# Group loads and record stores in pieces per tile, and tile loads issued by GpSimd instead of SyncE

### What is the reference?

```python
def step(state, inp):
    q_t, k_t, v_t, a_t, b_t = inp
    pred = jnp.einsum('bhde,bhd->bhe', state, k_t)
    error = v_t - pred
    update = jnp.einsum('bhe,bhd->bhde', b_t[..., None] * error, k_t)
    state = a_t[..., None, None] * state + update
    out = jnp.einsum('bhde,bhd->bhe', state, q_t)
    return (state, out)
```

### What does the change do?

The group load of the third and the fourth group is made in eight pieces, one per tile; the attention store of a group in four pieces and the inverse store in two, one per tile. The two loads of each tile are issued by GpSimd, behind its multiplies of the same iteration, instead of by SyncE. LEAD stays 5 and the number of buffers 4.

```diff
--- before.py
+++ after.py
@@ -1123,6 +1123,18 @@
                 sp.dma_start(ab[:].rearrange("p t h -> p (t h)"),
                              d["ab"].rearrange("(c t) n -> c (t n)", t=C)[rows]).then_inc(s["kk_in"], 16)
 
+            def load_rows(g, n):
+
+                if n == 0:
+                    sp.wait_ge(s["kk_free"], g)
+                rows = slice(g * P, (g + 1) * P)
+                sp.dma_start(kk_qk[:, :, 2 * n:2 * n + 2].rearrange("p a t h i -> p a (t h i)"),
+                             d["gram"].rearrange("c (b a r) f -> (c b) a (r f)", b=B, a=2)
+                             [rows, :, 2 * n * H * C:(2 * n + 2) * H * C]).then_inc(s["kk_in"], 16)
+                if n == C // 2 - 1:
+                    sp.dma_start(ab[:].rearrange("p t h -> p (t h)"),
+                                 d["ab"].rearrange("(c t) n -> c (t n)", t=C)[rows]).then_inc(s["kk_in"], 16)
+
             def load_end(g):
                 sp.wait_ge(s["end_out"], 16 * (g + 1))
                 if g >= 2:
@@ -1130,20 +1142,6 @@
                 for q in range(NQ):
                     sp.dma_start(end_decay[q * QUAD:q * QUAD + HD, g % 2],
                                  d["end"][q, g * GROUP:(g + 1) * GROUP].partition_broadcast(HD)).then_inc(s[f"end{g % 2}"], 16)
-
-            def load(t):
-                if t.j % GROUP == 0:
-                    sp.wait_ge(s["att_out"], 16 * (t.j // GROUP + 1))
-                    sp.wait_ge(s["inv_out"], 16 * (t.j // GROUP + 1))
-                at_least(sp, s["kv"], t.j - 3)
-                at_least(sp, s["kd"], t.j - 3)
-                at_least(sp, s["tbd"], t.j - 3)
-                at_least(sp, s["kab_v"], t.j - 3)
-                at_least(sp, s["kab_s"], t.j - 3)
-                at_least(sp, s["gq"], t.j - 3)
-                sp.dma_start(qkv_in[:, t.p4:t.p4 + 1].rearrange("p a n h e -> p a (n h e)"),
-                             tok_t[:, tile_rows(t), 0:3 * D]).then_inc(s[f"in{t.p4}"], 16)
-                sp.dma_start(rec_in[:, t.p4:t.p4 + 1], rec_t[:, tile_rows(t)]).then_inc(s[f"in{t.p4}"], 16)
 
             def spread_y(t):
                 sp.wait_ge(s["ysb"], t.j + 1)
@@ -1167,13 +1165,13 @@
                                  ).then_inc(s[f"out{u}"], 16)
 
             def iteration(t):
-                sk.do(load, t.plus(LEAD))
                 if t.j + LEAD < TILES and (t.j + LEAD) % GROUP == 0:
                     load_end((t.j + LEAD) // GROUP)
                 sk.do(store, t.plus(-1))
                 sk.do(spread_y, t.plus(2))
-                if t.j % GROUP == 2 and t.j // GROUP + 2 < GROUPS:
-                    load_group(t.j // GROUP + 2)
+                g, part = (t.j + LEAD) // GROUP + 2, (t.j + LEAD) % GROUP
+                if g < GROUPS and 6 <= part < 6 + C // 2:
+                    load_rows(g, part - 6)
 
             load_group(0)
             load_group(1)
@@ -1309,22 +1307,26 @@
                 act.wait_ge(s["biased"], g + 1)
                 act.activation(gates[:], ab[:], ACT.Sigmoid).then_inc(s["gates"], 1)
 
-            def store_att(g):
+            def store_att(g, first, end):
+
                 act.wait_ge(s["att_ready"], g + 1)
                 rec = d["rec"].rearrange("r (j n) -> r j n", j=C)[g * P:(g + 1) * P]
-                act.dma_start(rec[:, :, H * C:REC], record[:, :, H * C:REC]).then_inc(s["att_out"], 16)
-                act.dma_start(d["end"].rearrange("q c (b m) -> c b q m", b=B)[g * GROUP:(g + 1) * GROUP]
-                              .rearrange("c b q m -> (c b) q m"),
-                              chunk_end[:].rearrange("p (q m) -> p q m", q=NQ)).then_inc(s["end_out"], 16)
-
-            def store_inv(g):
+                act.dma_start(rec[:, first:end, H * C:REC], record[:, first:end, H * C:REC]).then_inc(s["att_out"], 16)
+                if first == 0:
+                    act.dma_start(d["end"].rearrange("q c (b m) -> c b q m", b=B)[g * GROUP:(g + 1) * GROUP]
+                                  .rearrange("c b q m -> (c b) q m"),
+                                  chunk_end[:].rearrange("p (q m) -> p q m", q=NQ)).then_inc(s["end_out"], 16)
+
+            def store_inv(g, first, end):
                 act.wait_ge(s["inv_ready"], g + 1)
                 rec = d["rec"].rearrange("r (j n) -> r j n", j=C)[g * P:(g + 1) * P]
-                act.dma_start(rec[:, :, 0:H * C], record[:, :, 0:H * C]).then_inc(s["inv_out"], 16)
+                act.dma_start(rec[:, first:end, 0:H * C], record[:, first:end, 0:H * C]).then_inc(s["inv_out"], 16)
 
             gate_values(0)
-            store_att(0)
-            store_inv(0)
+            for n in range(4):
+                store_att(0, n * 4, n * 4 + 4)
+            for n in range(2):
+                store_inv(0, n * 8, n * 8 + 8)
 
             def iteration(t):
                 sk.do(lambda u: copy_s(u, 0), t)
@@ -1338,10 +1340,10 @@
                 g, part = (t.j + LEAD) // GROUP + 1, (t.j + LEAD) % GROUP
                 if g < GROUPS and part == 0:
                     gate_values(g)
-                if g < GROUPS and part == 6:
-                    store_att(g)
-                if g < GROUPS and part == PARTS:
-                    store_inv(g)
+                if g < GROUPS and 6 <= part < 10:
+                    store_att(g, (part - 6) * 4, (part - 6) * 4 + 4)
+                if g < GROUPS and PARTS <= part < PARTS + 2:
+                    store_inv(g, (part - PARTS) * 8, (part - PARTS) * 8 + 8)
 
             sk.run(iteration, FIRST, PEEL, END)
 
@@ -1417,7 +1419,7 @@
                 return a.unsqueeze(2).broadcast_to([P, H, t])
 
             def begin(g):
-                dve.wait_ge(s["kk_in"], 32 * (g + 1))
+                dve.wait_ge(s["kk_in"], 32 * (g + 1) if g < 2 else 64 + 16 * (C // 2 + 1) * (g - 1))
                 dve.wait_ge(s["inverse"], done[0])
                 dve.tensor_tensor(ab[:], ab[:], ab_bias[:].unsqueeze(1).broadcast_to([P, C, 2 * H]),
                                   ALU.add).then_inc(s["biased"], 1)
@@ -1428,7 +1430,7 @@
                 if first == 0:
                     dve.wait_ge(s["gates"], g + 1)
                     if g > 0:
-                        dve.wait_ge(s["att_out"], 16 * g)
+                        dve.wait_ge(s["att_out"], 64 * g)
                         dve.wait_ge(s["end_out"], 16 * g)
                     step(dve.tensor_scalar(neg_b[:], beta, -1.0, None, ALU.mult))
                     row_done[0] = done[0]
@@ -1456,7 +1458,7 @@
             def lower(g):
 
                 if g > 0:
-                    dve.wait_ge(s["inv_out"], 16 * g)
+                    dve.wait_ge(s["inv_out"], 32 * g)
                 for t in range(1, C):
                     last = step(dve.tensor_tensor(inv[:, 0:t, :, t].rearrange("p j h -> p h j"), kk[:, t, :, 0:t],
                                                   wide(neg_b[:, t], t), ALU.mult))
@@ -1521,6 +1523,21 @@
             pool.wait_ge(s["clear"], 2)
             sk = Unrolled(pool, TILES, 4)
 
+            def load(t):
+                if t.j % GROUP == 0:
+                    pool.wait_ge(s["att_out"], 64 * (t.j // GROUP + 1))
+                    pool.wait_ge(s["inv_out"], 32 * (t.j // GROUP + 1))
+                at_least(pool, s["kv"], t.j - 3)
+                at_least(pool, s["kd"], t.j - 3)
+                at_least(pool, s["tbd"], t.j - 3)
+                at_least(pool, s["kab_v"], t.j - 3)
+                at_least(pool, s["kab_s"], t.j - 3)
+                at_least(pool, s["gq"], t.j - 3)
+                pool.dma_start(qkv_in[:, t.p4:t.p4 + 1].rearrange("p a n h e -> p a (n h e)"),
+                             tok_t[:, tile_rows(t), 0:3 * D]).then_inc(s[f"in{t.p4}"], 16)
+                pool.dma_start(rec_in[:, t.p4:t.p4 + 1], rec_t[:, tile_rows(t)]).then_inc(s[f"in{t.p4}"], 16)
+
+
             def scale(dst, src, factor):
                 return pool.tensor_tensor(dst, src, factor.unsqueeze(2).broadcast_to([P, H, HD]), ALU.mult)
 
@@ -1546,6 +1563,7 @@
             def iteration(t):
                 sk.do(token_scale, t.plus(4))
                 sk.do(query_scale, t.plus(3))
+                sk.do(load, t.plus(LEAD))
 
             sk.run(iteration, FIRST, PEEL, END)
```

### Where does the old version spend its time?

The page is one execution under the profiler, slowest core; times in us unless marked ns, Lnnn a source line. Parts: engine busy times, 40 slices in busy tenths (PEclk is TensorE's granted clock), DMA queues, the critical chain, the costliest instruction groups (busy, mean ns, idle before and its releaser), DMA issues. The chain is left out here.

```text
span 1836.9 us, 59663 instructions
## 1 busy us (share of the span) xinstructions
PE 1227.4 (67%) x20196; PEld 1019.9 (56%) x20197; DVE 1223.3 (67%) x2971; ACT 1003.5 (55%) x2484; POOL 592.1 (32%) x728
## 2 busy tenths in 40 slices
PE   0058887058888888500888788798996980688870
PEld 0047776057777777400566566566775970577760
DVE  1646665359999999568866877884442656466653
ACT  0357676046666666301666667677884543577760
POOL 0622221613333333422443333343320216222226
PEclk9999999579999999755789889999997995799995
DMA  7921111634444444236777787777765989211116
GB/s 258 270 71 52 51 51 45 182 97 161 162 163 162 160 159 168 97 127 237 209 231 206 215 248 218 211 197 206 200 177 161 332 283 276 66 51 51 51 49 178
DMA packets 210354, 298.03 MB, mean 162 GB/s; under 512 B 39378, under 2 KB 157778, under 8 KB 209234
## 3 DMA queue, kind: packets, MB, share of 16 engines
q1 hardware_dynamic: 180882, 256.54, 45.3%
q10 hardware_dynamic: 23232, 23.63, 3.9%
q0 software_dynamic: 6144, 16.79, 3.1%
HBM read 147.40 MB, written 122.19 MB: 147 GB/s over the span
## 5 line engine op out<-in xcount | busy, mean ns | idle before, releaser
L1525 POOL TENSOR_TENSOR c_kv<-c_qkv_in,c_rec_in 128x256 f32<-128x256 f32 x128 | 112.8, 901 | 370.7 <-DMA c_rec_in<-records 369.8
L1040 POOL TENSOR_TENSOR a_kbd<-a_kqt,const_mask_sb 128x1024 f32<-128x1024 f32 x64 | 125.7, 1964 | 284.4 <-ACT a_kqt L944 284.4
L1237 PE MATMUL c_ps_s<-c_ybd,c_state 128*16 128x128 f32 x4096 | 144.0, 297 | 59.9 <-issue 51.7
L1237 PEld LDWEIGHTS c_ps_s<-c_ybd,c_state 128*16 128x16 f32 x4096 | 121.2, 105 | 79.2 <-issue 71.3
L1017 DVE TENSOR_TENSOR a_kbd<-a_kqt,const_mask_sb 128x1024 f32<-128x1024 f32 x64 | 147.3, 2302 | 9.8 <-ACT a_kqt L944 9.8
L1396 DVE TENSOR_TENSOR c_state<-c_ps_st,c_tmp 128x256 f32<-128x256 f32 x128 | 51.9, 420 | 128.3 <-PE c_ps_st L1244 125.5
L650 DVE TENSOR_TENSOR fe_h_hl<-fe_psh,fe_h_hl 128x512 fp32r<-128x512 f32 x160 | 110.3, 691 | 31.0 <-ACT fe_h_hl L592 27.6
L1199 PE MATMUL c_ps_wwt<-c_tbd,c_kv 64*32 64x64 f32 x4096 | 58.5, 235 | 107.5 <-DVE c_tbd L1373 95.0
L493 PE MATMUL fe_psx<-const_ident_sb,fe_xs 128*128 128x128 f32 x160 | 32.4, 286 | 136.1 <-DMA fe_xs<-slot_rows 136.1
L450 POOL CAST fe_cur1a<-fe_w1a 128x256 fp32r x80 | 32.0, 400 | 282.4 <-PE fe_psa L506 269.2
L889 PE MATMUL a_ps_g<-a_kbd,a_kqt 128*32 128x128 f32 x2048 | 74.1, 283 | 70.2 <-issue 28.9
(11 more groups left out here) (175 smaller groups left out, 3756.2 us busy)
## 6 DMA issues: line engine op xcount, KB each, us to landing
c_ybd<-c_y_sb SPq DMA_DIRECT2D x256, 128.0 KB
c_qkv_in<-projections SPq DMA_DIRECT2D x64, 384.0 KB, 3.5
c_rec_in<-records SPq DMA_DIRECT2D x64, 296.0 KB, 3.9
projections<-a_proj SPq DMA_DIRECT2D x64, 256.0 KB, 2.7
projections<-a_tok SPq DMA_DIRECT2D x64, 256.0 KB, 2.1
chunk_products<-a_gram SPq DMA_DIRECT2D x64, 256.0 KB, 2.3
c_kk_qk<-chunk_products SPq DMA_DIRECT2D x4, 4096.0 KB, 12.9
records<-c_record ACTq DMA_DIRECT2D x4, 2688.0 KB, 13.5
```

Source lines behind the costliest of these rows:

```text
L1040: pool.tensor_tensor(kbd[:, t.p, 1].rearrange("p h (b t) -> p h b t", b=B), kqt[:, t.p, B:2 * B, 0].unsqueeze(1).broadcast_to([P, HALF, B, ...
L1237: last = pe.matmul(ps_s[m * QUAD:m * QUAD + HD, b], state[:, t.p, b, m], ybd[:, t.p, :, m, b], start=True, stop=True)
L1525: return pool.tensor_tensor(dst, src, factor.unsqueeze(2).broadcast_to([P, H, HD]), ALU.mult)
```

### How fast was the old version?

| | |
|---|---|
| median of three runs | 1845.63 us |
| profiled execution: time, span | 1838.64 us, 1836.9 us |
| PE, DVE, ACT, POOL busy over the span | 67%, 67%, 55%, 32% |
| spread DMAs (L1155): start of the first and of the last | 877.6 us, 1388.9 us |
| PE busy between 1340 and 1360 us (no inversion running) | 19.60 of 20 us |
| group load (L1121), issue to landing, median of 4 | 12.9 us |
| record stores of ScalarE (L1315, L1323), medians of 4 | 13.5 us and 9.2 us |
| pair of multiplies c_kv while VectorE inverts (from 1015.88 us) | 2.51 us |

### What happened to the run time?

Run time went up by 3.6%.

The changed kernel takes 1913.5 us (median of 4 runs, 1904.97 to 1917.29) where the kernel before takes 1845.9 on the same chip: a ratio of 1.036, 95% interval 1.031 to 1.040, or 68 us slower. The profiled execution has a span of 1914.9 us. The spreads of the recurrence (now L1153) start from 877.4 to 1469.7 us, 592 us apart where they were 511 apart, so the whole difference of 78 us between the two spans lies in the recurrence.

The account below looks back on a forecast made before the run. The prediction took GpSimd's loads to pace the recurrence, 7.3 us a tile against 6.8 where TensorE is 98% busy. A stall gain of 40 us and a loop cost of 50 made +10 on 1845.6: 1855 us, range 1820 to 1892.

Parts of the forecast that it names:

- Some 57 us of stalls stand near the group loads and record stores, and pieces recover 40 of them.: In the recurrence, about 57 us of stalls near two group loads and six stores; 17 stay, a gain of 40 us.
- The move adds a serial round on GpSimd: issue, landing, four multiplies, next issue.: On GpSimd, token_scale(t+5) waits for the just-issued load(t+5), and the next load stands behind the scales; 7.3 us against 6.8.
- The round takes 7.3 us in a quiet tile and 8.0 while VectorE inverts.: GpSimd's loop: +10 us over some 20 quiet tiles, +36 over some 30 tiles during inversion not stalled before.
- its landing term: In GpSimd's round, second load issue to data takes 3.65 us, as SyncE's load takes.
- The landing stays what it was.: Loads issued by GpSimd take 3.65 us from second issue to data, the time read from SyncE's load.
- The sum: Whole kernel: -40 us from stalls and +50 from GpSimd's loop give +10 us on 1845.6.
- The way to the other side, in which GpSimd's loads land within 3 us and the kernel takes 1810 us.: Recurrence: loop stays 6.8 us a tile, only the stall gain remains; chance of faster by over 0.2% was 0.34.
- the 50 predicted for it: GpSimd's serial loop: +10 us in quiet tiles, +36 while VectorE inverts, +4 for a serial start.

### Why the prediction missed: the loads left the queue in which they stood behind the spreads

The forecast was 1855 us within 1820 to 1892, slower with a chance of 0.58. The kernel became slower, but took 1913.5, outside the range. The main cause is the move of the two tile loads to GpSimd: with the loads back on SyncE and the pieces kept, the kernel took 1808.1 us, so the move costs 105 us and the pieces gain 39. And the move costs that much because the loads and the spreads (the four DMAs of a tile that bring c_y_sb into c_ybd, the operand of TensorE's advance), one behind the other in SyncE's queue before, are now in flight together and land late together: with the spreads cut to 1/32 of their bytes the same move costs 17 us (1812.2 against 1795.6).

- *Some 57 us of stalls stand near the group loads and record stores, and pieces recover 40 of them.* Right: the pieces alone gain 39 us (1847.1 to 1808.1), and ScalarE's waits for the spreads fell from 46.2 us, the longest 7.5, to 18.5, the longest 3.8.
- *The move adds a serial round on GpSimd: issue, landing, four multiplies, next issue.* Right as a mechanism. The trace shows GpSimd waiting for its own load in all 64 tiles, 358 us in total; issuing the load ahead of the multiplies, not behind them, cuts the round and gives back 48 us (1865.5).
- *The round takes 7.3 us in a quiet tile and 8.0 while VectorE inverts.* This step failed, in its landing term. The step from the first issue to the second took 0.58 us, less than the 1.25 us taken from the gather, and the multiplies up to the next issue 2.6 against 2.35. But the time from the second issue to its data was put at 3.65 us, as SyncE's load had it, and was 5.7 us in a quiet tile (median of all 5.8). So the round took 8.9 us in quiet tiles and 9.1 with the inversion.
- *The landing stays what it was.* That was assumed, and it is why the term failed: the number was read where the loads followed the spreads in one queue. In the first tiles after the change, before any spread runs, c_kv starts 3.6 us after the issue of the record's load (857.24 to 860.87); with spreads running it takes 5.8, and with the spreads emptied 3.8. The Trainium skill, "DMA: Bandwidth & Descriptors", section "Queues, rings and completion order", says that a DMA engine takes turns, packet by packet, between the queues that have work for it. By that rule two queues with work at once delay each other, and the trace agrees: the loads' landing rose from 3.9 to 5.8 us and that of a tile's spreads from at most 5.2 to 7.8 us, while the engines' busy share in quiet tiles fell from 0.69 to 0.58.
- *What the prediction left out altogether: the spreads land later too, and TensorE waits for them.* With the load issued ahead of the multiplies, the kernel still took 1865.5 us, 57 more than the pieces alone, and TensorE waited 54.6 us for c_ybd; it waited 5.4 us for it where the changed kernel's spreads were emptied. On SyncE's queue alone, with the same bytes and no load from GpSimd, issuing the loads just ahead of the spreads instead of behind them raised 1808.1 to 1890.0 us, with 58.2 us of such waits. Some 17 of these 82 us are waits for record stores at three group starts; the rest shows that late spreads are enough for most of a loss like that of the move.
- *TensorE pays twice.* After 2.05 us of waiting for c_ybd, 64 matmuls of the advance took 3.57 us against 1.94, at a mean granted clock of 0.54 of full speed over these 3.57 us, near the lower of its two levels (1.2 and 2.4 GHz). In quiet stretches the mean granted clock was 0.87 of full speed after the change and 1.00 before. The sum had no term for this. In the traces the advance's matmuls were busy 174.6 us against 144.0, and TensorE idle before them 104.4 us against 59.9: of the 78 us between the two spans, 31 are slower matmuls and 44 waiting.
- *The way to the other side, in which GpSimd's loads land within 3 us and the kernel takes 1810 us.* Its condition did not occur, but its time did where the collision was taken away: with the spreads emptied and a landing of 3.8 us the loop ran at 6.85 us a tile and the kernel took 1812.2. So the round at an undisturbed landing costs about the 17 us above, not the 50 predicted for it, and that is less than the 39 us which the pieces gain. That the kernel became slower, as forecast, was therefore luck: by these runs the round with the landing that the prediction assumed would not have made it so.

Not settled: what part of the 17 us is the round, and what is the software queue; and whether the 57 us that are left with the load issued first come from the moment at which the loads start or from the second queue as such. With the load first, a gate that held each load back until the latest spreads had landed gave 1882.7 us, but its loads went out 0.7 us ahead of the next spreads, so it did not part them. A second c_y_sb buffer moved nothing (1864.8 against 1865.5): the advance itself waits for the spreads (47.7 us).

### What carries over to other kernels?

The order in a queue can protect an urgent transfer. Before moving transfers off a queue, look at what stood ahead of them and who waits for that: here 680 KB of loads, issued five tiles ahead, stood behind 512 KB of spreads that have one iteration to land, and losing that order made up most of the 105 us that the move cost. Where the same engine issues a load and consumes it, put the issue ahead of the work on the tile before, since otherwise every landing is in its loop (48 us here); and take a landing time only from a place where the same transfers run beside it. Two independent parts of a change deserve two measurements: one of these was worth 39 us, hidden under the other's loss of 105.

### What did the runs show of the hardware?

A load issued from GpSimd costs that engine little (0.55 to 0.58 us each) and lands about as fast as one from SyncE if the spreads do not run beside it: in the two kernels with emptied spreads the record's load had a median landing of 3.8 us from GpSimd and 4.1 us from SyncE.

VectorE's four c_tbd operations of a tile ran beside GpSimd's multiplies after the change, since both wait for the same landing. Their median rose from 348 to 707 ns, and GpSimd's pair from 1.20 to 1.25 or 1.41 us:

```profile
1359.68 2.23 DVE L1375 TENSOR_SCALAR c_tbd<-c_rec_in,const_mask_b_sb 128x256 f32<-128x256 f32 x4 [3.20 <-DMA c_rec_in<-records]
```

With the load first in GpSimd's iteration, which parts them, the four took 1.14 us:

```profile
1333.32 1.14 DVE L1375 TENSOR_SCALAR c_tbd<-c_rec_in,const_mask_b_sb 128x256 f32<-128x256 f32 x4
```

The Trainium skill, "SBUF — State Buffer", section "SBUF: two separate sides", says that VectorE in some of its modes and GpSimd share one pair of ports, which one of them holds for a whole instruction while the other blocks. The doubled median agrees with that. It was no main cause: with the spreads emptied and the loads on GpSimd the median was the same, 706 ns, and the kernel took 1812.2 us.
